# Ternary weight quantisation on VectorE: two passes over an integer intermediate for three passes through a rounding constant

### What does this kernel compute?

```python
xn = _layernorm(x)
x = x + attn(xn) + ffn(xn)          # attn: 16 heads of 64, T = 2048, C = 1024

def act_quant(x):
    scale = 127.0 / jnp.clip(jnp.max(jnp.abs(x), axis=-1, keepdims=True), 1e-05)
    return jnp.clip(jnp.round(x * scale), -128, 127) / scale
def weight_quant(w):
    scale = 1.0 / jnp.clip(jnp.mean(jnp.abs(w)), 1e-05)
    return jnp.clip(jnp.round(w * scale), -1, 1) / scale      # w1 (4096, 1024), w2 (1024, 4096)

def ffn(x):
    h = bit_linear(x, w1)           # einsum of act_quant(x) and weight_quant(w1)
    h = silu(depthwise_conv1d(h))   # 3 taps along the tokens, 4096 channels
    return bit_linear(h, w2)
```

### What was edited?

The first pass of a chunk multiplies by the scale, takes the minimum with 1 and writes the result over the chunk as 32-bit integers, so that the conversion on the write rounds. The second reads the integers, takes the maximum with -1 and writes fp8. The pass that added the rounding constant is gone, and the subtraction of it too. The table of costs from which the stream is laid out has two entries for a "z" chunk, of 0.8 and 0.9, in place of three, of 0.8, 0.8 and 0.9.

```diff
@@ layout of the stream @@
     part_us = {"w": [1.2], "x": [0.9, 1.2, 0.5, 1.8], "m": [0.3], "gap": [14.0],
-               "z": [0.8, 0.8, 0.9]}
+               "z": [0.8, 0.9]}
@@ strm_task, kind "z" @@
                     sc = sw[:, 0:1] if n < W1CH else sw[:, 1:2]
-                    v.tensor_scalar(wt, wt, sc, 1.0, OP.mult, OP.min).then_inc(sem("wz"), 1)
-                elif part == 1:
-                    v.wait_ge(sem("wz"), 2 * n + 1)
-                    v.tensor_scalar(wt, wt, -1.0, meff[:, 0:1],
-                                    OP.max, OP.add).then_inc(sem("wz"), 1)
+                    v.tensor_scalar(wt.bitcast(I32), wt, sc, 1.0,
+                                    OP.mult, OP.min).then_inc(sem("wz"), 1)
                 else:
-                    v.wait_ge(sem("wz"), 2 * n + 2)
+                    v.wait_ge(sem("wz"), n + 1)
                     if n < 4:
                         v.wait_ge(sem("pq_pe"), J_X)
                     else:
                         v.wait_ge(sem(f"wqst{n % 4}"), 16 * (n // 4))
-                    v.tensor_scalar(z8[:, (n % 4) * 1024:(n % 4 + 1) * 1024], wt,
-                                    meffneg[:, 0:1], None, OP.add, saturate=False).then_inc(
-                                        sem("wqv"), 1)
+                    v.tensor_scalar(z8[:, (n % 4) * 1024:(n % 4 + 1) * 1024], wt.bitcast(I32),
+                                    -1.0, None, OP.max, saturate=False).then_inc(sem("wqv"), 1)
```

### What does the profiler show before the change?

The page is one execution under the profiler, slowest core; times in us unless marked ns, Lnnn a source line. Parts: engine busy times, 40 slices in busy tenths (PEclk is TensorE's granted clock), DMA queues, the critical chain, the costliest instruction groups (busy, mean ns, idle before and its releaser), DMA issues.

```text
span 1125.6 us, 28290 instructions; the slowest of 8 cores (1120.3 to 1125.6 us)
## 1 busy us (share of the span) xinstructions
PE 1059.7 (94%) x9138; PEld 555.4 (49%) x9138; DVE 847.7 (75%) x1311; ACT 815.0 (72%) x1142; POOL 239.6 (21%) x262
## 2 busy tenths in 40 slices
PE   2799999999999999999879999899999999999998
PEld 1455565555565555555544444444444444444443
DVE  5648888898848888888616878777777777778766
ACT  3789999899999999999995666466666665557100
POOL 3400000000000000000120222343424332432684
PEclk9999999999999999999999999999999999999999
DMA  8777668676626868666662554484444544453362
GB/s 221 204 130 183 179 185 210 181 201 186 185 50 177 197 171 199 194 189 201 150 152 85 158 181 146 147 241 114 149 142 149 152 149 150 144 152 110 111 188 93
DMA packets 84059, 183.05 MB, mean 163 GB/s; under 512 B 24816, under 2 KB 28944, under 8 KB 83920
## 3 DMA queue, kind: packets, MB, share of 16 engines
q1 hardware_dynamic: 79248, 172.52, 52.4%
q0 software_dynamic: 4240, 8.69, 5.7%
q10 hardware_dynamic: 432, 0.04, 0.0%
HBM read 164.44 MB, written 25.17 MB: 168 GB/s over the span
## 4 chain that ended last, share of the span: by engine, by line
PE 78%; ACT 8%; DVE 6%; issue 5%; DMA 2%; POOL 1%; SPq 0%; DVEq 0%; ACTq 0%; POOLq 0%
PE psC L930 17%; PE psA L948 16%; PE psS L514 11%; PE psV L531 8%; ACT probs L417 6%; PE psQ L470 5%; PE psQ L461 5%; PE psQ L477 5%; PE psA L916 5%; PE psC L948 2%; DMA xhead<-x 1%; DVE amw L1095 1%; PE psQ L489 1%; PE psQ L483 1%; PE psS L445 1%
## 5 line engine op out<-in xcount | busy, mean ns | idle before, releaser
L417 ACT ACTIVATE probs<-psS 128x1024 bf16<-128x1024 f32 x512 | 497.5, 1031 | 34.3 <-PE psS L514 21.4
L930 PE MATMUL psC<-xqT,w1q_sb 128*128 128x512 bf16 x1024 | 241.0, 379 | 0.0
L948 PE MATMUL psA<-w2q_sb,hq 128*128 128x512 fp8e4 x896 | 212.6, 379 | 8.2 <-DVE hq L1121 8.1
L834 POOL TENSOR_TENSOR h_act<-h_act,shb_sb 128x512 f32<-128x512 f32 x128 | 165.6, 1298 | 228.2 <-DVE hq L1121 197.6
L531 PEld LDWEIGHTS psV<-v_sb,probs 128*128 128x128 bf16 x4096 | 179.7, 97 | 63.8 <-issue 18.2
L514 PE MATMUL psS<-qT,kroll 64*128 64x512 bf16 x1024 | 199.6, 385 | 10.9 <-ACT probs L417 9.7
L531 PE MATMUL psV<-v_sb,probs 128*128 128x65 bf16 x4096 | 200.6, 194 | 1.4 <-ACT probs L417 0.7
L930 PEld LDWEIGHTS psC<-xqT,w1q_sb 128*128 128x128 fp8e4 x1024 | 98.6, 98 | 114.8
L1079 DVE SCALAR_TENSOR_TENSOR u_sb<-psC,cws,u_sb 128x511 f32<-128x511 f32 x128 | 95.8, 749 | 76.9 <-ACT u_sb L859 56.5
L948 PEld LDWEIGHTS psA<-w2q_sb,hq 128*128 128x128 bf16 x896 | 86.9, 98 | 116.0 <-issue 13.5
L853 ACT ACTIVATE u_sb<-psC,edge,cws 128x1 f32<-128x1 f32 x96 | 33.8, 352 | 126.9 <-PE psC L930 126.9
(11 more groups left out here) (105 smaller groups left out, 994.3 us busy)
## 6 DMA issues: line engine op xcount, KB each, us to landing
strm<-w_t SPq DMA_DIRECT2D x128, 512.0 KB, 5.3
w2q_sb<-w2q_stage SPq DMA_DIRECT2D x112, 256.0 KB, 2.7
w1q_sb<-w1q_stage SPq DMA_DIRECT2D x64, 256.0 KB, 3.1
xhead<-x SPq DMA_DIRECT2D x16, 512.0 KB, 7.7
strm<-x SPq DMA_DIRECT2D x16, 512.0 KB, 5.2
xarea<-x SPq DMA_DIRECT2D x16, 512.0 KB, 5.8
res_stage<-xarea SPq DMA_DIRECT2D x16, 512.0 KB, 3.4
xarea<-res_stage SPq DMA_DIRECT2D x16, 512.0 KB, 6.0
```

The lines of the kernel that those rows point to most:

```text
L417: s.activation(out=probs[:, (i % NP) * 1024:(i % NP + 1) * 1024], in_=psS[:, b * 1024:(b + 1) * 1024], func=AF.Exp, scale=0.125, bias=-B0) ...
L834: g.tensor_tensor(h_unit(r), h_unit(r), shb_unit(r), OP.mult).then_inc(sem("f_qa"), 1)
L930: mm = t.matmul(mbank(g), w1q_sb[:, o + cc * 256:o + cc * 256 + 128], xqTv[:, cc, tb * 512:tb * 512 + 512], start=(cc == 0), stop=(cc == N ...
L948: return t.matmul(gbank(k, j), hq[:, o:o + 128], w2q_sb[:, w:w + 512], start=(jc == 0), stop=(jc == NJC - 1))
```

### What were the times without the change?

| what | value |
|---|---|
| time, median of 3 runs | 1125.65 us (1125.26 to 1128.76) |
| the profiled execution | 1127.57 us, span of its slowest core 1125.6 us |
| spans of the 8 cores | 1120.3 to 1125.6 us |
| busy share: TensorE, VectorE, ScalarE, GpSimd | 94%, 75%, 72%, 21% |
| granted TensorE clock, share of full speed | 0.994 to 0.997 |
| chain that ended last | TensorE 78%, ScalarE 8%, VectorE 6%, issue 5%, DMA 2% |
| bytes moved by DMA | 183.05 MB, mean 163 GB/s |

### Faster or slower?

The kernel needs nearly the same time, 0.25% less.

Twenty runs of each kernel were timed side by side. The changed kernel takes 1124.67 us (median), the kernel before 1127.53 us in the same series: a ratio of 0.9975, with a 95% interval of 0.9965 to 0.9985. That is a gain of about 2.8 us, between 1.7 and 3.9 us by the interval. In some runs the cores of one die show a lower clock and the time is longer; ratios and intervals leave such runs out, medians do not.

The account below looks back on a forecast made before the run. The prediction took TensorE to set the pace in the attention stage, with ScalarE close behind. From 1125.65 us it took 1 us for the layout and nearly nothing for the removed pass: 1124.6 us, range 1119 to 1130 us.

Parts of the forecast that it names:

- The removed pass is off the path: Attention stage: one VectorE pass per chunk, 64 times 751 ns, 48.1 us, goes; nearly nothing of it lies on the path.
- Integers do not cost the rate: Quantising passes in the attention stage: the two that stay should keep about 750 ns each, whatever type is written.
- The strongest way to a slower kernel: Rival in attention: integer passes take about 1.45 us each, TensorE waits, about 1165 us; slower by over 0.3% had chance 0.21.
- The gain comes from the layout: Attention stream: cost falls from about 321 to 270 us, weight and x parts spread over more steps; 1 us gain.
- the 1 us allowed for VectorE's hold on TensorE: From 100 to 300 us VectorE gets less dense; TensorE waited only 1.7 us for v's evacuation there: 1 us gain.
- The average load that the forecast read: Attention, 200 to 300 us: VectorE busy 87.58 of 100 us, below TensorE at 97.79 and ScalarE at 90.86.
- The cost in the late stretch: Second half of attention: 64 loads and stores in about 185 us, not 226; DMA share 0.71 to about 0.85, little cost.

### Why was the prediction right, and which of its terms was too small?

The forecast was 1124.6 us, with 1 us of gain from 1125.65 us. The kernel came to 1124.67 us, but its gain against runs of the same series is 2.8 us. That the time agrees so closely is luck: the three runs of before that the forecast started from lay 1.9 us under the later median of twenty (1127.53 us), and this made up for a gain forecast too small. In what follows the 512 exponentials of the attention stage are used as a timer: "ahead at the 256th exponential" compares its start, counted from the first one, with that in the kernel before, as the median of the eight cores.

**The removed pass is off the path: right, and shown.** The forecast said that nearly nothing of the 48.1 us of VectorE reaches the end, because TensorE sets the pace where the passes run. With the two passes alone, and every part of VectorE's stream left at its old step, the kernel took 1127.04 us (ratio 0.9997, interval 0.9985 to 1.0008). VectorE became 39.4 us lighter between 375 and 550 us, and TensorE's busy time there went from 172.34 to 172.37 us.

**Integers do not cost the rate: right.** The forecast took 750 ns for both passes; they take 748 and 692 ns. The strongest way to a slower kernel, passes of about 1.45 us and a time of 1165 us, did not come about. (By its own terms, 186 us of passes and 45 us of evacuations in 185 us, it would have been some 46 us more, about 1171 us.) The Trainium skill, Vector Engine (DVE) Microarchitecture Reference, section 5.1, lists the conditions of the doubled rate with both tensors in SBUF and names placement and shape, but no type for it. The trace agrees: f32 to f32 in 748 to 751 ns, f32 to int32 in 748 ns and int32 to fp8 in 692 ns, all for 1024 elements, while the evacuations out of PSUM take 747 to 751 ns for 512. Why the last pass is 59 ns shorter than before was not isolated: its input type changed, its operation too, and its [128, 1] operand became a constant.

**The gain comes from the layout: right in kind, too small in size.** The main cause of the 2.8 us is the layout: the removed pass shortens the cost of VectorE's stream in the table from about 321 to 270 us, and the fixed layout then spreads the sums of the weights and the quantisation of x over more steps, early in the attention stage. The layout alone, with all three passes kept, was 4.30 us ahead at the 256th exponential, nearly as far as the change (4.47 us, of which 3.68 us are left at the 480th).

The term that was too small is the 1 us allowed for VectorE's hold on TensorE. The forecast took it from one line of the waits, TensorE's 1.7 us for the evacuation of v. On core 5, between 98 and 340 us, six lines of TensorE's waits name VectorE, 3.5 us in all. With the change there are two, 1.7 us in all, and ScalarE's waits for scores fall from 13.0 to 11.3 us.

The average load that the forecast read, 87.58 busy us in 100, was about right: on core 5, over groups of 32 exponentials from the 32nd to the 192nd, VectorE was busy for 85 to 93% of the time, and 81 to 82% with the change. It is the order of the work in VectorE's queue that such an average does not show. The densest group, from the 64th to the 96th exponential, had VectorE busy for 31.4 of 33.7 us and TensorE for all of them, while in the group from the 160th to the 192nd, at 31.4 of 35.1 us, TensorE stood still for 1.3 us. And the sums of the weights lay on the chain itself. Here are VectorE's pieces of 0.4 us and more in the chain of waits, core 5 of the kernel before, between 176 and 213 us (start, us, what):

```profile
176.00 0.73 DVE ctx L620
176.73 0.40 DVE v_sb L609
...
194.12 1.55 DVE wsum L655 x2
...
196.37 0.41 DVE xqT L623
...
196.97 1.21 DVE wsum L655
198.18 0.41 DVE v_sb L609
...
210.75 0.46 DVE wsum L655
...
211.88 0.48 DVE v_sb L609
212.35 0.86 DVE wsum L655
```

Sums of 1.21 us stand in VectorE's queue ahead of an evacuation, TensorE's next job waits for that PSUM bank, the scores behind that job come late, and ScalarE's next exponential with them. One such place in the timeline, core 5 of the kernel before. First VectorE, which works through three sums, three evacuations and a small reciprocal before it comes to the cast at 239.16 us:

```profile
234.10 2.33 DVE L655 TENSOR_REDUCE wsum<-strm 128x1 f32<-128x1024 f32 x2
236.39 0.75 DVE L600 TENSOR_SCALAR kroll<-psQ,bkc 128x512 bf16<-128x512 f32 x1
237.06 1.21 DVE L655 TENSOR_REDUCE wsum<-strm 128x1 f32<-128x1024 f32 x1
238.18 0.20 DVE L639 RECIPROCAL rden<-psV 128x8 f32<-128x8 f32 x1
238.48 0.75 DVE L644 TENSOR_TENSOR cn<-psV,rden 128x256 bf16<-128x256 f32 x2
```

Then the cast and what waits for it:

```profile
239.16 0.68 DVE L623 CAST xqT<-psQ 128x512 bf16<-128x512 f32 x1
...
240.09 0.38 PE L489 MATMUL psQ<-identb_s,qbuf 128*128 128x128 bf16 x4 [0.48 <-DVE xqT L623]
...
241.65 1.02 ACT L417 ACTIVATE probs<-psS 128x1024 bf16<-128x1024 f32 x1 [0.81 <-PE psS L514]
```

TensorE stands still for 0.48 us, and ScalarE for 0.81 us; the latter stands in the wait list as "PE psS", a wait for scores, and not under VectorE's name. The chain over 98 to 271 us sums it up, first the kernel before, core 5:

```profile
by line: PE psS L514 24.2%; PE psV L531 19.5%; PE psQ L470 10.9%; PE psQ L461 10.6%; PE psQ L477 9.6%; issue 7.4%; PE psQ L489 4.1%; DVE wsum L655 3.8%; DVE strm L674 1.9%; PE psQ L483 1.6%; DVE v_sb L609 1.5%; DVE ctx L620 0.9%; DVE tiny L
```

Then the changed kernel, core 5:

```profile
by line: PE psS L514 30.9%; PE psV L531 24.6%; PE psQ L461 13.1%; PE psQ L477 12.6%; PE psQ L470 12.3%; PE psQ L489 4.0%; PE psQ L483 1.9%; issue 0.5%; DVE tiny L668 0.1%; DVE qT L606 0.0%; DVEq L596 0.0%; DVEq L605 0.0%
```

The sums have 3.8% of that chain before and none after. That it is VectorE's load was tested from both sides. Halving the sums in the old layout, so that VectorE falls from 153.12 to 130.78 us between 98 and 271 us, brings 2.13 us by the 480th exponential (the whole kernel took 1126.41 us, ratio 0.9992 with an interval of 0.9978 to 1.0005, so by the total alone this gain is not shown). Adding 0.54 us ahead of each sum in the new layout takes 4.2 of its 4.5 us away by the 256th exponential and the rest by the 288th: 1128.78 us, ratio 1.0006 (0.9995 to 1.0017).

**A second part of about 1.4 us stays between the layouts when the sums are light.** With half sums VectorE is busy for 130.78 of 173 us in the old layout and 119.91 us in the new one, and the new one is still ahead, by 3.52 against 2.13 us. That this is the order of the pieces is argued, not shown. From the 32nd to the 192nd exponential the old layout has 16, 20, 20, 16 and 24 matmuls that transpose x in its five groups of 32, and the new one 16 in each. Some steps stay long though VectorE is lighter. On core 5, with half sums, it is 1.85, 1.88 and 1.72 us from the 52nd, the 106th and the 186th exponential of the old layout to the next, where 1.04 us are usual, and the changed kernel has its own such steps at the 202nd, 218th and 234th (1.54 to 1.72 us). The first of these, from the timeline of VectorE of the changed kernel, core 5:

```profile
271.50 0.81 DVE L674 TENSOR_SCALAR strm<-strm,tiny,meff 128x1024 f32<-128x1024 f32 x1
272.49 0.81 DVE L681 TENSOR_SCALAR qbuf<-strm,meffneg,tiny 128x1024 bf16<-128x1024 f32 x1 [0.18 <-DVE strm L674]
273.22 0.75 DVE L620 TENSOR_SCALAR ctx<-psQ,bvc 128x512 bf16<-128x512 f32 x1
273.89 0.48 DVE L609 TENSOR_SCALAR v_sb<-psQ,keep 128x256 bf16<-128x256 f32 x1
```

And of its TensorE, at the same place:

```profile
273.43 0.39 PE L514 MATMUL psS<-qT,kroll 64*128 64x512 bf16 x2
274.62 0.60 PE L477 MATMUL psQ<-wv_sb,xnT 128*128 128x256 bf16 x4 [0.80 <-DVE v_sb L609]
```

The two passes over an x tile (L674, L681) stand ahead of two evacuations, and TensorE waits 0.80 us for the PSUM bank. The same four instructions stand in the same order at the 106th exponential of the old layout with half sums. None of these places was taken out alone, so how the 1.4 us divide between the number of transposes and such collisions stays open.

**The cost in the late stretch: right.** The forecast allowed the DMA share to rise from 0.71 to about 0.85 at little cost. It rose from 0.72 to 0.83, TensorE was as busy as before, and VectorE waited 0.2 us in all for a store of the quantised weights. The reserve is small on VectorE's side: with the third pass put back into the new layout, VectorE was busy for 157.75 of 175 us, TensorE waited up to 2.0 us at a time for the scaled attention rows to leave PSUM, and the kernel took 1137.34 us (ratio 1.0078).

### What carries over to other kernels?

When a schedule is laid out from a table of costs, work taken off an idle part of an engine can still pay, because the layout moves other work; test the two apart by changing the code with the old table, and the table with the old code. An engine that is 88% busy and works its queue in order can hold up the engine that sets the pace without ever being full: look at what stands in its queue ahead of the work that empties the other's buffers, add up all the waits that bear its name, and look for it on the chain. When reading its load, take the busy time; a sum of durations counts overlaps twice, and here made 33.0 us out of 30.1. Time a repeated unit, here from one exponential to the next: a difference of a quarter of a per cent, hard to see in the total, stood out there, where two kernels that should agree did so within 0.2 us.

### What did the runs show of the hardware?

In the last 31 exponentials of the attention stage TensorE has gaps (it is busy for 20.97 of 25 us from 550 to 575 us on core 5 of the kernel before), and on most cores its granted clock then falls for a few microseconds from 2.4 to 1.2 GHz. In the profiled runs a core without such a fall takes 28.58 us from the 480th to the 511th exponential, one with a single fall 29.7 to 30.4 us with one exception (30.6 us), one with two 30.9 to 31.2 us: about 1.3 us each. Two cores had a longer fall and took 31.5 and 32.4 us. Core 5 of the old layout with half sums has two falls (stretches of 7 us, columns as in the answers above; the clock is the third number from the end):

```profile
561.00:568.00 7.00, 6.12 (x74) 3.73 (x74) 1.02 (x2) 6.01 (x7) 0.94 (x1) 0.76 1.01 235
...
575.00:582.00 7.00, 5.45 (x69) 3.25 (x66) 0.99 (x4) 6.33 (x8) 1.38 (x1) 0.80 0.30 110
```

Five of the eight cores of that kernel had two falls there, where the kernel before had one such core, and so its 2.13 us at the 480th exponential became 0.79 us at the 511th. A gain of this size upstream can be eaten by one more fall of the clock downstream; what set off the second fall was not tried.
